# Grouped convs in eight 64x32 array tiles with three split products, and the small key-value products in four column tiles

**Profile.** The page is one execution under the profiler, slowest core; times in us unless marked ns, Lnnn a source line. Parts: engine busy times, 40 slices in busy tenths (PEclk is TensorE's granted clock), DMA queues, the critical chain, the costliest instruction groups (busy, mean ns, idle before and its releaser), DMA issues.

```text
span 1005.2 us, 18881 instructions; the slowest of 8 cores (979.0 to 1005.2 us)
## 1 busy us (share of the span) xinstructions
PE 860.6 (86%) x7764; PEld 515.9 (51%) x7764; DVE 604.6 (60%) x964; ACT 437.1 (43%) x670; POOL 362.7 (36%) x363
## 2 busy tenths in 40 slices
PE   0688856999889999878899888499998899999887
PEld 0267424575445647444465763248544564754455
DVE  4899487544438753434787967764443785444376
ACT  0687754422226442211478658352222544312263
POOL 0759885153215200001369508806051430001043
PEclk9999987999999999988999999599999999999999
DMA  8133520114552012686237000010466201135615
GB/s 235 41 117 132 214 82 1 61 57 140 138 122 50 1 60 59 188 189 164 43 97 268 2 2 0 1 53 25 138 148 142 62 1 52 38 125 153 137 33 168
DMA packets 55525, 93.98 MB, mean 93 GB/s; under 512 B 4240, under 2 KB 23440, under 8 KB 54416
## 3 DMA queue, kind: packets, MB, share of 16 engines
q1 hardware_dynamic: 55440, 92.78, 32.8%
HBM read 38.92 MB, written 17.04 MB: 56 GB/s over the span
## 4 chain that ended last, share of the span: by engine, by line
PE 62%; DMA 11%; DVE 9%; POOL 7%; issue 5%; SPq 3%; ACT 2%; DVEq 0%; ACTq 0%; POOLq 0%
PE PS L1545 18%; PE PS L1462 12%; DMA CT<-QKV 8%; PE PS L1422 4%; PE PS L1579 3%; PE PS L1397 3%; PE PS L1413 3%; PE PS L1486 3%; POOL X L561 2%; PE PS L1643 2%; PE PS L1528 2%; PE PS L1652 2%; POOL QKV L550 2%; SPq L508 2%; PE PS L1497 2%
## 5 line engine op out<-in xcount | busy, mean ns | idle before, releaser
L1545 PE MATMUL PS<-CT,CW 128*32 128x512 f16 x3840 | 240.5, 392 | 28.3 <-DVE CT L1056 28.3
L658 POOL TENSOR_TENSOR OQ<-OQ,DN 128x512 f32<-128x512 f32 x24 | 30.6, 1277 | 398.5 <-ACT DN L851 398.5
L1545 PEld LDWEIGHTS PS<-CT,CW 128*32 128x32 f16 x3840 | 101.8, 97 | 137.4 <-issue 49.0
L1462 PE MATMUL PS<-XN,W 128*128 128x512 f16 x528 | 118.6, 388 | 1.5 <-DVE QKV L1065 1.0
L1056 DVE COPY CT<-CT 64x2176 f16<-64x2176 f16 x96 | 72.4, 794 | 77.4 <-DMA CT<-QKV 76.9
L1065 DVE SCALAR_TENSOR_TENSOR QKV<-PS,QKV 128x512 f16<-128x512 f32 x96 | 65.6, 690 | 52.9 <-ACT QKV L824 52.9
L824 ACT ACTIVATE QKV<-PS 128x512 f16<-128x512 f32 x96 | 56.9, 598 | 75.9 <-PE PS L1462 69.5
L1462 PEld LDWEIGHTS PS<-XN,W 128*128 128x128 f16 x528 | 52.1, 99 | 67.0 <-issue 12.1
L653 POOL TENSOR_SCALAR X<-X,VEC 128x512 f32<-128x512 f32 x32 | 56.3, 1773 | 55.3 <-DVE QKV L1065 55.3
L849 ACT ACTIVATE DN<-PS,CO 128x512 f32<-128x512 f32 x32 | 22.0, 687 | 98.8 <-PE PS L1528 98.4
L1078 DVE TENSOR_SCALAR VTb<-PS,MX 124x512 f32<-124x512 f32 x36 | 26.7, 750 | 52.1 <-PE PS L1413 52.0
(11 more groups left out here) (174 smaller groups left out, 1635.8 us busy)
## 6 DMA issues: line engine op xcount, KB each, us to landing
CT<-QKV SPq DMA_DIRECT2D x192, 144.5 KB
CW<-wc_split SPq DMA_DIRECT2D x48, 320.0 KB, 3.6
XN<-in_x SPq DMA_DIRECT2D x16, 512.0 KB, 9.4
X<-in_x SPq DMA_DIRECT2D x4, 2048.0 KB, 11.1
QA<-OQ SPq DMA_DIRECT2D x32, 256.0 KB, 6.0
out_y<-X SPq DMA_DIRECT2D x16, 512.0 KB, 4.3
wc_split<-CW SPq DMA_DIRECT2D x6, 640.0 KB, 3.4
WPA<-in_wpa SPq DMA_DIRECT2D x16, 128.0 KB, 4.6
```

The source lines that it names most:

```text
L1462: last = MM_(PS[:, n % 4, :].rearrange("p (c b w) -> p c b w", c=NC // 2, w=W), W1[:, a, k, ty, :], half_rows(b, k, bh, t), start=(i == 0) ...
L1545: last = MM_(PS[32 * g:32 * g + 32, 2 * m + ch, :].rearrange("p (b w) -> p b w", w=W), CW[:, m, g, a, dx, :], mv, start=(i == 0), stop=(i ...
```

**Timings so far.**

| | before |
|---|---|
| time, median of two runs | 1005.21 us |
| profiled execution, its own time | 1006.99 us |
| its span on the slowest core (core 1) | 1005.2 us |
| spans of the eight cores | 979.0 to 1005.2 us |
| TensorE matmul busy | 860.6 us (86%), 7764 instructions |
| VectorE, ScalarE, GpSimd busy | 604.6, 437.1, 362.7 us |
| chain of waits, by engine | PE 62%, DMA 11%, DVE 9%, POOL 7%, issue 5% |
| of that: conv matmuls, DMA CT<-QKV | 18%, 8% |
| DMA: bytes, packets | 93.98 MB, 55525 |

**Task.**

```python
# layer 0, on x: (16, 256, 64, 64)
xn = rmsnorm(gn(x), g_norm)
q, k, v = split(einsum('bchw,oc->bohw', xn, W_qkv))         # 4 heads x 32 channels each
context = einsum('bhdn,bhen->bhde', softmax(k, n), v)
out = einsum('bhde,bhdn->bhen', context, softmax(q, d)) * SCALE
x = x + rmsnorm(einsum('bchw,oc->bohw', out, W_out) + b_out, g_out)

# layer 1
qkv = conv1x1(gn(x), w_qkv)                                  # 768 channels
dw = depthwise_conv_5x5(qkv, w_dw, padding=2)
agg = einsum('goi,bgihw->bgohw', w_pw, dw.reshape(B, 96, 8, H, W))
t = concat([qkv, agg]).reshape(B, 64, 24, hw).transpose(0, 1, 3, 2)
q, k, v = relu(t[..., :8]), relu(t[..., 8:16]), t[..., 16:]
kv = einsum('bhnd,bhne->bhde', k, pad_with_ones(v))
out = einsum('bhnd,bhde->bhne', q, kv)
out = out[..., :-1] / (out[..., -1:] + 1e-15)
x = x + batchnorm(conv1x1(out, w_proj))
```

**Modification.** A conv now uses 64 partitions per group: 8 channels x 4 rows, and the same one row block lower. High and low of the values lie one behind the other in the free dimension, and TensorE forms three products (high x high, high values x low weights, low values x high weights); low x low is no longer formed. CT's upper and lower 64 partitions hold two groups each, each group has two column tiles, one for either half of the image, and the eight matmuls of a term go to eight tiles of 64x32. The two row halves write the same PSUM partitions in two banks. lower_rows makes four copies of 32 partitions instead of two of 64. CW holds half the bytes and has four buffers, filled ahead of time. The attended branch's and the direct branch's key-value products and layer 0's context are formed as four diagonal blocks of 32x33, one in each column tile, instead of one of 128x129. The diff, cut to its core:

```diff
-        CT = sb("CT", [P, 2, 4, (NB + 1) * WP], F16)
-        CW = sb("CW", [P, 2, 4, 2, TAPS, 32], F16)
+        CT = sb("CT", [P, 2, 2, 2, (NB + 1) * WP], F16)
+        CW = sb("CW", [P, CWR, 2, 2, TAPS, 32], F16)
...
-        VTb = sb("VTb", [P, 2, 4, P + 1])
+        VTb = sb("VTb", [P, 2, 4, 4, 33])
...
+                for e in range(2):
+                    for R in range(2):
+                        sp.dma_start(wc_d[2 * m + e, 64 * R:64 * R + 64, :],
+                                     split_slot(m)[0][64 * e:64 * e + 64, 4 * R * GCOL:4 * (R + 1) * GCOL]
+                                     ).then_inc(s_wc[m % RING], 16)
...
-                    sp.dma_start(QA[32 * q:32 * q + 32, :, h * C:(h + 1) * C],
-                                 OQ[:, q % 2, h * C:(h + 1) * C]).then_inc(s_qa[h][q % 2], 16)
+                    for ch in range(2):
+                        sp.dma_start(QA[32 * q + 16 * h:32 * q + 16 * h + 16, :, ch * C:(ch + 1) * C],
+                                     OQ[64 * ch:64 * ch + 64, q % 2, h * C:(h + 1) * C]).then_inc(s_qa[h][q % 2], 16)
+
+            def conv_weights(pp, pair, n):
+
+                if pp * CONVS + n >= CWR:
+                    sp.wait_ge(s_conv, pp * CONVS + n - CWR + 3)
+                sp.dma_start(CW[:, n % CWR, :, :, :, :].rearrange("p g h x m -> p (g h x m)"),
+                             wc_d[pair * CONVS + n]).then_inc(s_cw[n % CWR], 16)
...
+                    conv_weights(pp, pair, 0)
                     for n in range(CONVS):
                         q, ty = n // TY, n % TY
 
                         sp.wait_ge(s_conv, pp * CONVS + n + 1)
-
-                        sp.dma_start(CW[:, n % 2, :, :, :, :].rearrange("p g h x m -> p (g h x m)"),
-                                     wc_d[pair * CONVS + n]).then_inc(s_cw[n % 2], 16)
                         if q == 0:
                             sp.wait_ge(s_plo, pp * TY * NC + units_of(ty))
                         for g in range(4):
                             src = QKV[32 * q + g:32 * q + 32:4, ty, :, :, :, :]
-                            sp.dma_start(CT[0:64, n % 2, g, :], src.rearrange("c t h b w -> c (t h) (b w)")
-                                         ).then_inc(s_ct[n % 2], 16)
+                            low = 64 * (g // 2)
+                            sp.dma_start(CT[low:low + 32, n % 2, g % 2, :, :].rearrange("p h x -> p (h x)"),
+                                         src.rearrange("c t h b w -> c t (h b w)")).then_inc(s_ct[n % 2], 16)
+                        if n + 1 < CONVS:
+                            conv_weights(pp, pair, n + 1)
...
-                        if d % RB == 0:
-                            for m in range(2):
-                                act.wait_ge(s_qa[d // RB][m], (pp + 1) * (QUADS // 2) * 16)
-                        if d == 1:
-                            act.wait_ge(s_qa[1][0], (pp + 1) * (QUADS // 2) * 16)
+                        if d == 0:
+                            for h in range(2):
+                                for m in range(2):
+                                    act.wait_ge(s_qa[h][m], (pp + 1) * (QUADS // 2) * 32)
...
             def lower_rows(pp, n):
 
                 m = n % 2
                 dve.wait_ge(s_ct[m], (pp * (CONVS // 2) + n // 2 + 1) * 64)
-                for ch in range(2):
-                    a, b = ch * HB8 * WP, (ch + 1) * HB8 * WP
-                    V.tensor_copy(CT[64:128, m, :, a:b], CT[0:64, m, :, a + WP:b + WP]).then_inc(s_cth, 1)
+                for h in range(2):
+                    for low in (0, 64):
+                        V.tensor_copy(CT[low + 32:low + 64, m, :, h, 0:NB * WP],
+                                      CT[low:low + 32, m, :, h, WP:(NB + 1) * WP]).then_inc(s_cth, 1)
...
-                V.tensor_tensor(KVM[:, :], PS[:, 7, 0:P], m8, ALU.mult).then_inc(s_dkm, 1)
-                V.tensor_copy(KS[:, 0:1], PS[:, 7, P:P + 1]).then_inc(s_dks, 1)
+                V.tensor_tensor(KVM[:, :].rearrange("p (g m) -> p g m", g=4), blocks(7), m8.rearrange("p (g m) -> p g m", g=4),
+                                ALU.mult).then_inc(s_dkm, 1)
+                V.tensor_copy(KS[:, 0:1], PS[:, 7, 32:33]).then_inc(s_dks, 1)
...
-                            V.tensor_tensor(KVM[:, :], PS[:, 6, 0:P], mgt, ALU.mult).then_inc(s_kvm, 1)
-                            V.tensor_copy(KS[:, 0:1], PS[:, 6, P:P + 1]).then_inc(s_kvm, 1)
+                            both = PS[:, 6, 0:66].rearrange("p (h m) -> p h m", h=2)
+                            V.tensor_tensor(KVA, both[:, :, 0:32], bc(rowm.rearrange("p (o m) -> p o m", o=1), [P, 2, 32]),
+                                            ALU.mult).then_inc(s_kvm, 1)
+                            V.tensor_copy(KS[:, 0:2], both[:, :, 32]).then_inc(s_kvm, 1)
                         if what == "sel":
                             j = pp * QUADS + q
                             dve.wait_ge(s_sel, j + 1)
                             V.tensor_copy(KVS[:, 0:32], PS[:, 6, CH:CH + 32]).then_inc(s_kvs, 1)
-                            V.tensor_copy(KS[:, 1:2], PS[:, 6, CH + 32:CH + 33]).then_inc(s_kvs, 1)
-                            dve.wait_ge(s_kvs, j * 3 + 2)
+                            V.tensor_copy(KS[:, 2:4], PS[:, 6, CH + 32:CH + 34]).then_inc(s_kvs, 1)
+                            dve.wait_ge(s_kvs, j * 4 + 2)
                             if q >= 1:
                                 dve.wait_ge(s_den, pp * 2 * QUADS + 2 * q)
-                            V.tensor_scalar(DM[:, :], mgt, KS[:, 1:2], None, ALU.mult).then_inc(s_kvs, 1)
+                            for e in range(2):
+                                V.tensor_scalar(DM[:, e, :], mgt, KS[:, 2 + e:3 + e], None, ALU.mult).then_inc(s_kvs, 1)
...
-                    V.scalar_tensor_tensor(out=CX[:, :], in0=CX[:, :], scalar=KFC[:, d:d + 1], in1=PS[:, CBANK, 0:P + 1],
+                    V.scalar_tensor_tensor(out=CX[:, :], in0=CX[:, :], scalar=KFC[:, d:d + 1], in1=PS[:, CBANK, 0:33],
...
-                V.tensor_tensor(SM, PS[:, KTBANK, 0:P], m32, ALU.mult).then_inc(s_sm, 1)
+                for g in range(4):
+                    V.tensor_copy(SM[32 * g:32 * g + 32, 32 * g:32 * g + 32],
+                                  PS[32 * g:32 * g + 32, KTBANK, 32 * g:32 * g + 32]).then_inc(s_sm, 1)
...
+            TERMS = [(a, b, dx) for b, a in ((0, 0), (0, 1), (1, 0)) for dx in range(TAPS)]
...
-                    last = MM_(PS[:, CBANK, 0:P + 1], EKT[:, d % 2, j, :], VTb[:, d % 2, j, :], start=(j == 0), stop=(j == 3))
+                    for g in range(4):
+                        last = MM_(PS[32 * g:32 * g + 32, CBANK, 0:33], EKT[:, d % 2, j, 32 * g:32 * g + 32],
+                                   VTb[:, d % 2, j, g, :], start=(j == 0), stop=(j == 3))
...
-                    last = MM_(PS[:, 7, 0:P + 1], KTb[0:TP, u % 2, j, :], VTb[0:TP, u % 2, j, :],
-                               start=(u == 0 and j == 0), stop=(u == DU - 1 and j == 3))
+                    for g in range(4):
+                        last = MM_(PS[32 * g:32 * g + 32, 7, 0:33], KTb[0:TP, u % 2, j, 32 * g:32 * g + 32],
+                                   VTb[0:TP, u % 2, j, g, :], start=(u == 0 and j == 0), stop=(u == DU - 1 and j == 3))
...
-                                last = MM_(PS[:, 6, 0:P + 1], KTb[:, h, j, :], VTb[:, h, j, :],
-                                           start=(h == 0 and j == 0), stop=(h == 1 and j == 3))
+                                for g in range(4):
+                                    last = MM_(PS[32 * g:32 * g + 32, 6, 33 * h:33 * h + 33], KTb[:, h, j, 32 * g:32 * g + 32],
+                                               VTb[:, h, j, g, :], start=(j == 0), stop=(j == 3))
                             last.then_inc(s_akv, 1)
                         if what == "sel":
                             pe.wait_ge(s_kvm, j4 * 2 + 2)
-                            MM_(PS[:, 6, CH:CH + 32], KVM[:, :], sel, start=True, stop=True)
-                            MM_(PS[:, 6, CH + 32:CH + 33], tsum, KS[:, 0:1], start=True, stop=True).then_inc(s_sel, 1)
+                            for g in range(4):
+                                MM_(PS[32 * g:32 * g + 32, 6, CH:CH + 32], KVA[:, g // 2, :], sel[g], start=True, stop=True)
+                            MM_(PS[:, 6, CH + 32:CH + 34], tsum, KS[:, 0:2], start=True, stop=True).then_inc(s_sel, 1)
...
-                            if h == 0:
-                                pe.wait_ge(s_kvs, j4 * 3 + 3)
+                            pe.wait_ge(s_kvs, j4 * 4 + 3 + h)
                             if 2 * q + h >= 1:
                                 pe.wait_ge(s_dln, i)
-                            MM_(PS[:, 7, :], DM[:, :], OQ[:, q % 2, h * C:(h + 1) * C], start=True, stop=True).then_inc(s_den, 1)
+                            MM_(PS[:, 7, :], DM[:, h, :], OQ[:, q % 2, h * C:(h + 1) * C], start=True, stop=True).then_inc(s_den, 1)
                     if n < CONVS:
                         m = n % 2
```

(89 more changed lines are left out.)

16 lines of the change are left out of this document (9 added, 7 removed).

**Predicted.** The prediction took TensorE to bound the kernel (86% of the span busy, 62% of the chain of waits), the convs its largest part. Sum: 1005 - 30 (convs) - 12 (key-value products) + 2 (extra work) = 965 us, range 938 to 998.

**Effect.** Change in run time: -1.2%.

| | before | after |
|---|---|---|
| time, median | 1008.29 us (11 runs) | 995.94 us (12 runs) |
| ratio of after to before | | 0.9878, 95% interval 0.9849 to 0.9906 |
| profiled execution, its own time | 1006.99 us | 996.11 us |
| its span on the slowest core | 1005.2 us | 994.3 us |
| TensorE matmul busy | 860.6 us | 784.5 us |

A forecast was written before the change was run, and what follows sets the result against it.

The forecast's parts named there:

- The convs' work: All convs on TensorE: 720 groups of eight matmuls take 180 us where 960 groups of four took 240.5, 60 us less.
- The rival: Convs: row halves of a column group do not run together, 120 us more, near 1100 us; slower by over 2%: 0.09.
- Half of the gain given back: Conv feed: two CT buffers meet the latency oftener and VectorE's copies double, so 30 us of the gain stay.
- VectorE's extra time: VectorE's row copies for the convs: 96 more at 0.7 to 0.8 us, some 70 us of its time.
- Everything outside the conv stages: Work beside the convs: 12 us off for key-value products, most of it on the path, 2 us back for extra work.
- 12 us from the small key-value products: Key-value products and layer 0's context on TensorE: fewer columns, four times the instructions, weight loads set the pace, 12 us off.
- 2 us for the small extra work: Extra GpSimd, ScalarE and SyncE work: small, 2 us back.

**Why the forecast had the direction and not the size.**

**The main cause.** The change made TensorE's part of a conv shorter, and TensorE's part was not what a conv waited for. A CT buffer, which holds a conv's operand, runs in a loop: the conv ends, SyncE issues four DMAs (2.9 to 4.0 us, with 2.6 to 2.8 before), the data lands (4.6 us after the last issue in one case), VectorE copies it one row block lower, the conv starts. There are two such buffers, and one turn from the end of a conv to the first matmul on the refilled buffer took 10.2 us, with 10.9 in the kernel before. The change did not shorten this loop's issue, and it doubled VectorE's copies from 1.35 to 2.97 us a conv, from 0.9 to 1.6 us for those that the first matmul waits for. With the feed as it is, forming the fourth split product again cost 5 to 7 us (1001.06 us, against 995.94 as measured, or by the ratios to the kernel before on each chip). With half of CT's DMAs and half of the copies left out it cost 52.6 us (976.46 against 923.91 us). So the saved product, some 50 us of TensorE's time, nearly all went into waiting.

**The convs' work, right.** The forecast took 60 us off TensorE's conv time, eight tiles at the pace of four. The busy time fell by 53.6 us, from 240.5 to 186.9. The rival, that two row halves of a column group could not run together, put the kernel near 1100 us (120 us on top of 1005, less the 12 and plus the 2 of the small parts, are 1115) and is refuted: 64 matmuls took 1.95 us and seven groups of eight 1.73, where ten groups of four had taken 2.37.

**Half of the gain given back, the first step that failed.** The forecast named the cause, a loop of two buffers and doubled copies, and sized its toll at 30 us, half of the gain, without working it out from the loop. The copies alone, put as four into the kernel before, cost 40 us (1046.56 against 1006.14 us); with two of the four left out the changed kernel took 957.3 us, 36 to 39 less. The forecast let the convs keep 30 us; all four conv stages together shrank by 22.5 us, from 364.1 to 341.6, the savings of the attended branch included. The forecast gave VectorE's extra time as some 70 us (the copies' busy time rose by 88, from 72.4 to 160.6), but named only the wait ahead of the conv as its way into the kernel's time. When two of a conv's four copies were replaced by reductions that nobody waits for, the kernel took 979.56 us, so about half of their price was VectorE's time itself. It pushed evictions and with them the attended branch's transposes back: TensorE's wait ahead of these was 0.0 us before, 18.9 after, and 0.2 with two copies left out.

**Everything outside the conv stages, the second step that failed.** By the forecast it would have got some 6 us shorter: the part of the 12 us for key-value products that lies there (some 8 us, shared out by the busy time of the three groups) less 2 us of extra work. In the profiles it got 11.6 us longer, from 641.1 to 652.7. That is about 17 of the 29 us by which the span missed the forecast's gain; the conv stages are the other 12. In the profiles of the six variants of the changed kernel it took 646.6 to 650.4 us, so some 2 to 6 of the 11.6 belong to this one execution. The next two paragraphs are its two terms.

**12 us from the small key-value products, not seen in the span.** The busy time fell by far more, from 95.5 to 40.8 us, since four blocks run side by side. The forecast held weight loads to be the bound; 32 matmuls with their loads took 0.46 us. But TensorE waited instead (21.0 us ahead of these groups, 7.9 before), and the stretch ahead of the first conv, which holds such products of layer 0 and of the direct branch, took 211.2 us where it had taken 210.9. No run took this part alone, so its share of the time stays open.

**2 us for the small extra work, too low.** The largest visible part is the gather of QA, the attended branch's queries, at the end of each pass: in the new layout it is four DMAs instead of two, and ScalarE waits for both image halves of it, 6.7 us behind the issue in one pass where it was 4.4. TensorE's wait ahead of the matmuls that read it rose from 1.4 to 10.7 us over the four passes, and in that pass the first six of them took 2.90 us, 1.63 before, at a granted clock of 0.50. This was read from the traces and not tested by a run. The other part is again the copies: doubled in the kernel before, with nothing else changed, they made everything outside its conv stages 10.4 us longer in the profile (641.1 to 651.5).

**The clock, not in the forecast.** The granted clock was 0.952 on the slowest core before and 0.935 on the same core after. It shows where TensorE stood still: after 4.31 us of idle time 64 matmuls took 3.50 us instead of 1.95, at a granted clock of 0.53, 1.2 GHz where the others, at 1.00, ran at 2.4. The same 5760 conv matmuls that were 186.9 us busy here took 180.9 us with half of CT's DMAs and of the copies left out, where TensorE seldom waits.

**The sum.** With doubled copies on both sides, the change is worth 1046.6 - 995.9 = 51 us, where the forecast's terms without the toll come to 60 + 12 - 2 = 70; less 40 us for the doubled copies, where the forecast had 30, some 11 stay. The forecast had 965 us. That 995.94 us still lies under 998, the upper end of its range, is the width of the range and not the sum.

**What to carry to other kernels.**

Before a stage's arithmetic is cut, write its buffer loop down in time: end of use, issue, landing, preparation, next use. If the loop is near the stage's period, arithmetic saved in the stage turns into waiting, and a shorter loop pays: here 28 to 31 us for half of CT's DMAs, 36 to 39 for half of its copies and about 70 for both. A third buffer was not tried. Price a layout by what it does to the engine that prepares it: here a copy of 32 partitions took as long as one of 64, so half the partitions for the same bytes was twice the time. And ask how much other work stands in that engine's queue: about half of what the copies cost came from there.

**What the runs showed of the hardware.**

- Tiles of 64x32 run eight at a time at the pace of four tiles of 128x32: eight groups of eight with 512 columns each took 1.95 us and seven 1.73, ten groups of four took 2.37 us. The two row halves write the same PSUM partitions at the same time, in two banks. The Trainium skill, "TensorEngine Tiling (Array Packing)", section "Restrictions and Gotchas", says that different row tiles write to different PSUM banks; the kernel is laid out so, and no run here tried one bank.
- Small matmuls in column tiles overlap: 32 of 128x33 in f32 took 0.46 us, weight loads included, 14 ns each over all tiles and 57 ns for each of the eight that follow one another in a tile. The same page of the Trainium skill, section "Instruction Overhead", gives some 60 cycles of overhead for each matmul, which would be 25 ns at 2.4 GHz, an estimate; 32 of them one behind the other would be 0.8 us, so in this trace the overhead is not paid in a row across the tiles.
- VectorE's copy takes the same time for 32 partitions as for 64: median 720 ns for 2176 f16 elements per partition in both kernels. Beside GpSimd copies took longer: the four at 419.6 us took 5.13 us, with two GpSimd operations of 1.3 us in the same stretch, and four without one 2.97 us. The longest single copy was 1855 ns in the changed kernel and 1842 in the one before. That GpSimd is the reason was not tested.
